# An attention loop in which the values products lag the score products by two units

### What does this kernel compute?

```python
xn = _layernorm(x)
# Qf, Kf: (1, 16, 1024, 16) after scaling and swapping of the low parts
scores = jnp.einsum('bhqd,bhkd->bhqk', Qf, Kf) / jnp.sqrt(D)
scores = jnp.where(causal, scores, -inf)
probs = jax.nn.softmax(scores, axis=-1)
out = jnp.einsum('bhqk,bhkd->bhqd', probs, V)
attn = jnp.einsum('btc,oc->bto', out.transpose(0, 2, 1, 3).reshape(B, T, C), W_proj)
y = x + attn + ffn(xn)
```

### What does the change do?

The values product of a unit is issued two units after its scores instead of one. With it the evacuation of PVB, the normalisation and the low part of the output move one unit later in the programs of ACT, DVE and POOL, the projections 0 to 2 move one unit later in PE's program, and projection 3 of the first three groups comes after the loop, ahead of the last two values products. The three probability buffers stay as they are.

```diff
@@ gpsimd
-                if n >= 4 and (n - 4) % NATT in HALF_ENDS:
-                    low_output(half_of(n - 4))
+                if n >= 5 and (n - 5) % NATT in HALF_ENDS:
+                    low_output(half_of(n - 5))
@@ scalar
-                    if n > 0 and (n - 1) % NATT in HALF_ENDS:
-                        evacuate(n - 1)
+                    if n > 1 and (n - 2) % NATT in HALF_ENDS:
+                        evacuate(n - 2)
             evacuate(G * NATT - 1)
@@ vector
-                    if n >= 2 and (n - 2) % NATT in HALF_ENDS:
-                        normalise(half_of(n - 2), maxima)
+                    if n >= 3 and (n - 3) % NATT in HALF_ENDS:
+                        normalise(half_of(n - 3), maxima)
@@ tensor
-                    if g or i:
-                        values(*divmod(g * NATT + i - 1, NATT))
+                    if g or i > 1:
+                        values(*divmod(g * NATT + i - 2, NATT))
                     if turns(g, i):
                         turn_max(g + 1)
-                    if g == G - 1 and NATT - 5 <= i < NATT - 1:
-                        b = i - (NATT - 5)
+                    if g == G - 1 and NATT - 4 <= i < NATT - 1:
+                        b = i - (NATT - 4)
                         project(b, range(G if b < 2 else G - 1))
+            project(3, range(G - 1))
+            values(G - 1, NATT - 2)
             values(G - 1, NATT - 1)
             for b in (2, 3):
                 project(b, [G - 1])
```

### Where does the old version spend its time?

One profiled execution on the slowest core, in us unless ns is written; L12 is line 12 of the kernel. 1 busy time (PEld: TensorE's weight loads), 2 busy tenths in 40 slices (PEclk: granted clock), 3 DMA queues, 4 the chain that ended last, 5 costly groups with the idle time before them and its releaser, 6 DMA issues.

```text
span 290.2 us, 4278 instructions
## 1 busy us (share of the span) xinstructions
PE 249.9 (86%) x1522; PEld 169.1 (58%) x1522; DVE 185.5 (64%) x390; ACT 121.3 (42%) x268; POOL 113.2 (39%) x140
## 2 busy tenths in 40 slices
PE   0057799889999999799789999999999999969954
PEld 0046777668788888687655455554555543448613
DVE  3999628635776776667668977888669960331033
ACT  1023627322022122000157766576565779843530
POOL 8910500084757666634572405234013331551000
PEclk9999979999999999999999999999999999999995
DMA  5854004577675121110026400560000000001102
GB/s 178 245 87 146 0 2 69 137 142 194 155 146 182 38 72 38 40 36 2 0 45 106 68 8 0 98 105 18 5 2 0 0 3 3 0 3 36 38 0 72
DMA packets 20148, 18.29 MB, mean 63 GB/s; under 512 B 7312, under 2 KB 16536, under 8 KB 20128
## 3 DMA queue, kind: packets, MB, share of 16 engines
q1 hardware_dynamic: 20128, 18.03, 27.0%
HBM read 10.51 MB, written 1.08 MB: 40 GB/s over the span
## 4 chain that ended last, share of the span: by engine, by line
PE 60%; DVE 19%; ACT 8%; SPq 5%; DMA 3%; issue 3%; POOL 1%; ACTq 0%
PE bank L907 12%; PE bank L884 11%; PE bank L955 8%; PE bank L971 8%; PE bank L919 7%; DVE mx L716 6%; ACT prob L545 5%; PE bank L986 5%; SPq L331 5%; PE bank L860 3%; PE bank L887 3%; DVE veps L577 3%; PE bank L848 3%; ACT oraw L534 2%; DVE onrm L785 1%
## 5 line engine op out<-in xcount | busy, mean ns | idle before, releaser
L545 ACT ACTIVATE prob<-bank 128x512 f32<-128x512 f32 (+3 forms) x192 | 83.6, 497 | 53.2 <-PE bank L955 51.5
L716 DVE TENSOR_REDUCE mx<-bank 128x1 f32<-128x512 f32 (+3 forms) x160 | 94.1, 629 | 17.5 <-PE bank L887 11.1
L884 PE MATMUL bank<-k_stack,q_stack 128*128 128x512 f32 (+2 forms) x192 | 65.7, 374 | 2.1 <-DVE mx L716 1.2
L955 PE MATMUL bank<-q_stack,k_stack 128*128 128x512 f32 (+2 forms) x192 | 66.5, 393 | 1.0 <-DVE xs L759 0.9
L440 POOL TENSOR_SCALAR_AFFINE_SELECT prob<-prob 128x256 f32<-128x256 f32 x64 | 26.1, 415 | 69.4 <-ACT prob L545 69.2
L955 PEld LDWEIGHTS bank<-q_stack,k_stack 128*128 128x128 f32 x192 | 34.9, 191 | 28.0 <-ACT prob L545 15.7
L971 PE MATMUL bank<-prob,v_aug 128*32 128x512 f32 (+3 forms) x384 | 40.9, 498 | 2.1 <-ACT prob L545 1.5
L884 PEld LDWEIGHTS bank<-k_stack,q_stack 128*128 128x128 f32 x192 | 36.8, 192 | 8.1 <-DVE mx L716 4.8
L527 ACT ACTIVATE act_t<-bank 128x512 f32<-128x512 f32 x16 | 9.6, 599 | 51.5 <-PE bank L907 51.5
L425 POOL TENSOR_TENSOR act_t<-act_t,cwb 128x512 f32<-128x512 f32 x16 | 20.7, 1293 | 25.9 <-DMA cwb<-cw_scratch 25.9
L430 POOL TENSOR_TENSOR act_lo<-act_t,act_hi 128x512 fp32r<-128x512 f32 x15 | 19.4, 1291 | 27.4 <-DVE act_hi L703 27.4
(11 more groups left out here) (160 smaller groups left out, 365.4 us busy)
## 6 DMA issues: line engine op xcount, KB each, us to landing
cwb<-cw_scratch SPq DMA_DIRECT2D x16, 256.0 KB, 3.5
q_stack<-qT_hi SPq DMA_DIRECT2D x32, 64.0 KB, 2.5
k_stack<-kT_hi SPq DMA_DIRECT2D x32, 64.0 KB, 2.5
xs<-in_L_attn_x SPq DMA_DIRECT2D x4, 256.0 KB, 3.5
eraw<-in_L_ffn_gate_w SPq DMA_DIRECT2D x8, 128.0 KB, 2.7
eraw<-in_L_ffn_up_w SPq DMA_DIRECT2D x8, 128.0 KB, 2.9
eraw<-in_L_ffn_down_w SPq DMA_DIRECT2D x4, 256.0 KB, 4.6
xs<-in_L_attn_x SPq DMA_DIRECT2D x1, 1024.0 KB, 5.2
```

The lines of the kernel that those rows point to most:

```text
L545: nc.scalar.activation(prob[n % 3][:, hh, 0:w], STB[hh][:, wc - w:wc], ACT.Exp, scale=SCORE_SCALE).then_inc(p_done, 1)
L716: ins = nc.vector.tensor_reduce(mx[g % 2][:, piece, slots, qt], src[:, :, 0:w], AX, ALU.max)
L884: ins = nc.tensor.matmul(max_bank(g, i)[:, j * wc:(j + 1) * wc], qst[g % 3][:, slot(hh), qt * P:(qt + 1) * P], kst[g % 3][:, hh // 2, k0:k ...
L955: nc.tensor.matmul(STB[hh][:, 0:wc], kst[g % 3][:, hh // 2, kt * P:(kt + 1) * P], qst[g % 3][:, slot(hh), q0 + w - wc:q0 + w], start=True, ...
```

### How fast was the old version?

| what | value |
|---|---|
| median of 2 timed runs | 291.92 us (291.49 to 292.36) |
| profiled execution, its own time | 292.31 us |
| profiled execution, its span | 290.2 us |
| PE busy | 249.9 us (86%) |
| DVE busy | 185.5 us (64%) |
| ACT busy | 121.3 us (42%) |
| POOL busy | 113.2 us (39%) |
| exponentials (L545) busy, idle before them | 83.6 us, 53.2 us |
| values products (L971) busy, idle before them | 40.9 us, 2.1 us |

### What was predicted before the run?

It took PE as nearly full in groups 0 to 2 and ScalarE's gaps as the limit in the last group; 0.3 + 2.0 - 2.06 + 0.93 + 0.5 = 1.7 us off 291.92 gave 290.2 us, range 288.0 to 292.0.

### Did it help?

The edit cost 0.97% of the run time.

The changed kernel takes 295.52 us (median of 16 runs, 293.09 to 296.38), the kernel before 292.26 us (15 runs). The ratio is 1.0097, with a 95% interval of 1.0066 to 1.0129: slower by about 2.8 us by this ratio. The profiled execution of the changed kernel took 294.91 us, 2.60 us more than that of before.

The account below looks back on a forecast made before the run.

Parts of the forecast that it names:

- Groups 0 to 2: The three head groups with row maxima filling gaps: PE nearly full, so the longer lag returns 0.3 us for all three.
- ScalarE's idle time in the last group: Three gaps of ScalarE's exponentials in the last head group, 2.15 us together, of which about 2.0 us was expected back.
- The low half one unit later: GpSimd's low half of the output, behind one more unit's mask, was to cost 2.06 us ahead of the first projection.
- The prediction's strongest way to the other side: Short exponentials stay bound by one score bank per head, the 2.0 us don't come back: 292.55 us.
- The tail: From the first projection on: 0.93 us for one score set already done, about 0.5 us less PE idle before last values.
- the 0.63 us: PE's idle time ahead of the last values product, as the prediction gave it; about 0.5 us was to go.

### Why was the prediction wrong?

The prediction said 290.2 us, 1.7 us less than before, from five terms; the kernel took 295.5 us, by the ratio 2.8 us more.

The main cause is the low half of the output on GpSimd, which the change moves one unit later in GpSimd's program along with the values products. There it collides with VectorE's join of the row maxima, which took 0.85 to 0.87 us instead of 0.18, and it holds the first projection. Put back alone, with all else of the change left in, the low half brings the time from 1.0097 to 0.9959 of the kernel before, from 295.5 to 291.6 us. In the traces that is 5.50 us of the attention (149.51 to 144.01 us): 2.03 us at the three turns, 1.95 us ahead of the first projection, and 1.52 us in the stretch from that projection to the last values product. The prediction counted only the second of these. Without the three the change is a small gain: 0.95 us in the traces, 0.41% by the timed runs.

- Groups 0 to 2 were to be about neutral, 0.3 us gained, as PE is nearly full there. This step failed first. From the start of the attention to the third turn the changed kernel took 96.55 us instead of 94.22. PE's share of busy time said nothing of the turn, where PE waits for VectorE to finish a group's row maxima. Two things that the change moved came to lie just ahead of it, the low half and the normalisation. With the low half put back in these groups alone, VectorE's join fell from 0.86 to 0.18 us and each turn came 0.66 to 0.69 us sooner. What then remains is 0.75 us in each of groups 1 and 2, with PE still waiting 0.86 us at the turn instead of 0.23. The chain of waits runs there from the normalisation, one unit later now, through seven reductions back to back to the join; with a lag of one in these groups it is gone, but the normalisation was not moved by itself, so its part is read from the chain and not isolated. Group 0 looks 1.20 us shorter once the collision is out (24.48 to 23.28), but 0.85 us of that is a values product that the longer lag moves behind the turn, to be done later.
- Of ScalarE's idle time in the last group, 2.0 us were to come back. This step failed too, as its gaps did not shrink: the gaps summed to 2.15 us before and to 2.45 us after, at other places. The prediction took them for waits on one values product; with the longer lag another values product stands in the same place in PE's order. Spare score banks for three of the four heads changed nothing, and seven banks in turn for all of them gave 0.95 us. So the score banks held about half of what had been expected. The rest is read from PE: in the kernel before it was idle for only 0.78 us between the third turn and its wait for the low half, and with seven banks for 0.43 us. The prediction took PE for nearly full in groups 0 to 2 alone; in the last group too it had little time to give back. That PE's work holds these gaps is a reading of the traces, and no run isolates it.
- The low half one unit later was to cost 2.06 us ahead of the first projection. This was right in size: put back, the projection came 1.95 us sooner. As the 2.0 us that were to pay for it did not come, it stood as a loss. The prediction's strongest way to the other side was that only this cost would stay, at 292.55 us; it fell short by the turns and by the clock.
- The tail was to give back 0.93 us, as one set of scores would come ahead of the projection, and 0.5 us of idle time ahead of the last values product. The idle time there was 0.52 us (the 0.63 us that the prediction names are the idle time of a whole stretch of 10 us), and it went. The stage got shorter by about what was forecast: with PE kept busy in the wait, the stretch from the first projection to the last values product took 18.27 us, with the low half put back 18.34, against 20.02 before, about 1.7 us less. But the scores only changed their stage. From the third turn to the last values product, the kernel with the low half put back took 41.73 us instead of 42.99, a gain of 1.26 us. In the changed kernel the stretch from the projection on took 19.86 us, since PE's idle 2.68 us ahead of the projection was followed by a lower granted clock, 0.83 over the 10 us in question, and the projection took 4.26 us instead of 3.1. That took back what the tail had gained, and the prediction had no term for it.

The traced attention is 4.55 us longer and the timed ratio is worth 2.8 us. In the profiled execution of the changed kernel the work ahead of the attention, whose code is the same, was 1.95 us shorter, and 4.55 - 1.95 = 2.60 us is what the two profiled executions differ by. Why the timed runs show less than 4.55 us is not settled. One part may be the clock: five of the 16 timed runs of the changed kernel had a mean granted clock of 0.987 to 0.988 and took 293.1 to 293.7 us, the other eleven one of 0.973 to 0.983 and took 294.5 to 296.4 us. So the clock may not fall behind that wait in every execution, and the timed runs do not tell where it fell.

### What carries over to other kernels?

When a stage of a software pipeline is shifted by a unit, list everything that follows it on every engine, and look for what each shifted piece now runs beside and who waits for it. The part that hurt here was not the shifted matmul but the last piece behind it, 1.26 us on the engine with the most idle time, and it could have stayed where it was. A wait that moves rather than shrinks gives nothing back: before counting an idle gap as a gain, check that the same kind of instruction does not stand ahead of the next unit too, and that the engine which the gap waits for has idle time itself. And when the order of work changes, count the work between two marks before comparing the time between them.

### What did the hardware show that had not been expected?

- VectorE's join, a tensor_tensor of 128x16 with both inputs in SBUF, took 0.18 us alone and 0.85 to 0.87 us when GpSimd's tensor_tensor was running: in group 0 it started 0.43 us after that one and ended 0.04 us after it. The profile counts the wait as VectorE's busy time, not as idle time. The Trainium skill, page "SBUF — State Buffer", section "Who interferes with whom", says that a VectorE instruction with two SBUF inputs contends with a GpSimd instruction that reads SBUF, that the port pair which they share is locked exclusively, and that the order of issue decides which of the two blocks; the trace agrees, as the join came second and ended just behind the low half. The same section says that tensor_reduce never contends on trn2; the trace agrees here too, as the seven reductions took 4.26 us beside the low half and 4.26 us when only their end met it.
- PE's granted clock fell behind an idle time of 2.68 or 2.69 us ahead of the first projection, in each of the five profiles with that wait (0.66 to 0.83 over the 10 us from 260 us on; with seven banks it was 0.50 from 264 to 268 us, the lower of its two levels, 1.2 GHz instead of 2.4). It stayed at 1.00 there behind 2.12 us (before) and 0.73 us (low half put back), and when 11 added products filled the wait. Lengths tell it as well: the projection's 24 products took 4.2 to 5.5 us in the former, 3.0 to 3.1 us in the latter. The code up to that wait is the same in the changed kernel and in that with the added products, so there the idle time makes the difference.
